# Right operands of a cross layer: by pick matmuls, or by broadcast DMA and ScalarE copies

## The diff under test

The pick matrices, the pick matmuls and the high and low copies of x and y are gone. SP stores y of each tile to DRAM, as it does x, and loads each right operand by a DMA that repeats rows into an SBUF buffer `right_sb`; ScalarE copies it from there into its PSUM bank at the places of `ACT_RIGHT`. All four blocks are gathered in four parts with 16 k per tile; transposes write with a stride (`k::kt`), so that y and z are evicted by one contiguous relu each and summed without partial sums; GpSimd issues six gathers in a step in place of seven. The two parts of the mixed left operand are waited for separately. The core of the diff:

```diff
-PARTS = [4, 4, 2, 2]
+PARTS = [4, 4, 4, 4]
...
-PE_RIGHT = {0: (13, 1), 1: (14, 1), 2: (0, 0), 3: (0, 0), 4: (1, 0), 5: (4, 0), 6: (7, 0), 7: (10, 0)}
+ACT_RIGHT = {0: (10, 1), 1: (12, 1), 2: (16, 1), 3: (0, 0), 4: (2, 0), 5: (4, 0), 6: (6, 0), 7: (8, 0)}
...
-START_RIGHT = {0: (0, 3), 1: (0, 5), 2: (0, 5), 3: (0, 5), 4: (1, 4), 5: (1, 6), 6: (1, 9), 7: (1, 11)}
+START_RIGHT = {0: (0, 2), 1: (0, 4), 2: (0, 5), 3: (0, 5), 4: (1, 4), 5: (1, 4), 6: (1, 8), 7: (1, 8)}
...
-    done = [min(len(todo), 2 * x if x < 2 else 7 * x - 5 if x < 14 else 93 + 25 * (x - 14) // 4) for x in (s, s + 1)]
+    done = [min(len(todo), 2 * x if x < 2 else 8 * x - 6 if x < 4 else 6 * x + 2) for x in (s, s + 1)]
...
+        def put_right_x(queue, t, g):
+            queue.dma_start(right_sb[:, g, :],
+                            x_dram[t % LEFTS, RIGHT[g][1], 0:V, :].unsqueeze(1).broadcast_to([V, U, COLS])) \
+                .then_inc(landed[g], 16)
...
+        def put_right_y(queue, t, g):
+            b = RIGHT[g][1]
+            queue.dma_start(right_sb[:, g, :],
+                            y_dram[t % 2, V * b:V * (b + 1), :].unsqueeze(1).broadcast_to([V, U, COLS])) \
+                .then_inc(landed[g], 16)
...
-            for t in range(TILES):
+            for s in range(-2, TILES):
+                if s >= 0:
+                    sp.wait_ge(y_ready, s + 1)
+                    if s >= 2:
+                        for g in range(NGX, NG):
+                            sp.wait_ge(landed[g], 16 * (s - 1))
+                    sp.dma_start(y_dram[s % 2], y[0:HID, s % 2, :]).then_inc(y_saved, 16)
+                    sp.wait_ge(y_saved, 16 * (s + 1))
+                    for g in range(NGX, NG):
+                        if s:
+                            sp.wait_ge(right_in[g], s)
+                        put_right_y(sp, s, g)
+                t = s + 2
+                if t >= TILES:
+                    continue
...
+                sp.dma_start(x_dram[slot, :, 0:V, :], x_full[:]).then_inc(x_saved, 16)
...
+                    sp.dma_start(x_dram[slot, :, V:, :], x_dram[slot, :, U:U + SHIFTS - 1, :]).then_inc(x_wrapped, 16)
+                    for g in (0, 1, 3):
+                        sp.wait_ge(right_in[g], t)
+                        put_right_x(sp, t, g)
+                    for a in range(NA):
+                        put_left(sp, t, a)
+                for b in range(NBX):
+                    put_left_mix(sp, t, b)
+                sp.wait_ge(x_wrapped, 16 * (t + 1))
+                if t:
+                    sp.wait_ge(right_in[2], t)
+                for b in range(NBX):
+                    put_right_mix(sp, t, b)
...
-                    last = nc.tensor.transpose(right[0:F, ROWS_BANK, k * ns:(k + 1) * ns],
+                    last = nc.tensor.transpose(right[0:F, ROWS_BANK, k::kt],
...
-            def make_right(s, g):
...
-                nc.tensor.matmul(right[:, bank, :], pick[:, PICK_OF[RIGHT[g][1]], :], src, start=True, stop=True) \
-                    .then_inc(right_in[g], 1)
...
-            def low_x(t):
-                dve.wait_ge(x_hi, t + 1)
-                nc.vector.tensor_tensor(xs[HID:HID + F, t % 2, :], right[0:F, ROWS_BANK, :],
-                                        xs[0:F, t % 2, :].bitcast(F32), ALU.subtract).then_inc(x_lo, 1)
-
-            def low_y(t):
-                dve.wait_ge(y_hi, t + 1)
-                dve.wait_ge(y_full, t + 1)
-                nc.vector.tensor_tensor(ys[HID:P, t % 2, :], acc0[0:HID, :], ys[0:HID, t % 2, :].bitcast(F32),
-                                        ALU.subtract).then_inc(y_lo, 1)
...
+                sum_over_k(y[HID:P], ns, h_in[HID:P, 0, at:at + ns]).then_inc(summed0, 1)
...
-                nc.scalar.copy(xs[0:F, t % 2, :], right[0:F, ROWS_BANK, :]).then_inc(x_hi, 1)
+
+            def take_right(s, g):
+
+                bank = BANK[g]
+                of = s if g < NGX else s - 1
+                act.wait_ge(landed[g], 16 * (of + 1) * (NBX if RIGHT[g][1] == "mix" else 1))
+                if g < NGX:
+                    if bank == ROWS_BANK:
+                        act.wait_ge(x_stored, 2 if s <= 1 else min(s + 2, TILES))
+                    if s >= 2:
+                        act.wait_ge(multiplied, MULT[s - 1, LAST[g + NGX]] + 1)
+                    elif s == 1:
+                        act.wait_ge(multiplied, MULT[0, LAST[g]] + 1)
+                else:
+                    if bank == ROWS_BANK and s == 1:
+                        act.wait_ge(x_stored, 3)
+                    if s < TILES:
+                        act.wait_ge(multiplied, MULT[s, LAST[g - NGX]] + 1)
+                    else:
+                        act.wait_ge(multiplied, MULT[s - 1, LAST[g]] + 1)
+                nc.scalar.copy(right[:, bank, :], right_sb[:, g, :]).then_inc(right_in[g], 1)
...
             def relu0(t):
                 act.wait_ge(contracted, max(DONE[t, j] for j in range(NP0)))
                 if t >= 2:
-                    act.wait_ge(right_in[NG - 1], t - 1)
-                nc.scalar.activation(ys[0:HID, t % 2, :], acc0[0:HID, :], ACT.Relu, bias=bias0[0:HID]) \
-                    .then_inc(y_hi, 1)
-                if t >= 2:
                     act.wait_ge(summed0, t // 2)
-                kt = tile_place(t)[2]
-                nc.scalar.activation(y[HID:P, t % 2, :].rearrange("p (b k) -> p k b", k=kt),
-                                     acc0[HID:P, :].rearrange("p (k b) -> p k b", k=kt), ACT.Relu,
-                                     bias=bias0[HID:P]).then_inc(y_direct, 1)
-                act.wait_ge(y_hi, t + 1)
-                nc.scalar.activation(acc0[0:HID, :], acc0[0:HID, :], ACT.Relu, bias=bias0[0:HID]).then_inc(y_full, 1)
+                    act.wait_ge(y_saved, 16 * (t - 1))
+                nc.scalar.activation(y[:, t % 2, :], acc0[:], ACT.Relu, bias=bias0[:]).then_inc(y_ready, 1)
 
             def relu1(t):
                 act.wait_ge(contracted, max(DONE[t + 1, j] for j in range(NP0, NP)))
                 if t >= 2:
                     act.wait_ge(summed1, t // 2)
-                kt = tile_place(t)[2]
-                nc.scalar.activation(z[:, t % 2, :].rearrange("p (b k) -> p k b", k=kt),
-                                     acc1[:].rearrange("p (k b) -> p k b", k=kt), ACT.Relu,
-                                     bias=bias1[:]).then_inc(z_ready, 1)
+                nc.scalar.activation(z[:, t % 2, :], acc1[:], ACT.Relu, bias=bias1[:]).then_inc(z_ready, 1)
...
+            put_left(act, 0, 1)
+            put_right_x(act, 0, 1)
+            for a in (3, 5):
                 put_left(act, 0, a)
-            put_mix(act, 0, 2)
+            for g in (0, 1, 3, 2):
+                take_right(0, g)
...
+                for g in range(NG):
+                    for t in (s, s + 1):
+                        if 1 <= t <= (TILES - 1 if g < NGX else TILES) and right_place(t, g) == (s, j):
+                            take_right(t, g)
```

More of the change, by code:

```diff
@@ L70 @@
 ACT_RELU1 = 3
-DVE_LOW_X = 16
-DVE_LOW_Y = 13
 DVE_SUM0 = 6
 DVE_SUM1 = 9
-START_RIGHT = {0: (0, 3), 1: (0, 5), 2: (0, 5), 3: (0, 5), 4: (1, 4), 5: (1, 6), 6: (1, 9), 7: (1, 11)}
+START_RIGHT = {0: (0, 2), 1: (0, 4), 2: (0, 5), 3: (0, 5), 4: (1, 4), 5: (1, 4), 6: (1, 8), 7: (1, 8)}
 START_ROWS_2 = (1, 5)
 START_X_2 = (1, 6)
-START_LOW_X_2 = (1, 8)
 START_RELU0 = (1, 2)
-START_LOW_Y = (1, 4)
 def right_place(t, g):
-    at, ahead = PE_RIGHT[g]
+    at, ahead = ACT_RIGHT[g]
     return START_RIGHT[g] if t == 1 else (t - ahead, at)
@@ L96, in x_place @@
     return START_X_2 if t == 2 else (t - 2, ACT_X)
-def low_x_place(t):
-    return START_LOW_X_2 if t == 2 else (t - 2, DVE_LOW_X)
 def relu0_place(t):
     return START_RELU0 if t == 0 else (t, ACT_RELU0)
[L107 to L111, removed]
 def tile_place(t):
@@ L175 @@
 DONE = contraction_counts()
-PARTS_TO_FINISH = sum(1 for m, _ in PART_LIST if PARTS[m] < 4)
 def build(nc, ids, bases, dense, table, w0_plain, w0_split, w1_plain, w1_split, b0, b1, wt1, bt1, wt2, bt2, wt3,
-          pick_c, factors_c, out):
+          factors_c, out):
     with ExitStack() as ctx:
@@ L201, in build @@
         ident = sb("ident", [P, P], F32)
-        pick = sb("pick", [P, NPICK, P], F32R)
-        xs = sb("xs", [P, 2, COLS], F32R)
         x_full = sb("x_full", [F, COLS], F32)
         left = sb("left", [P, LEFTS * SLOTS, COLS], F32)
+        right_sb = sb("right_sb", [P, NG, COLS], F32)
         y = sb("y", [P, 2, COLS], F32)
-        ys = sb("ys", [P, 2, COLS], F32R)
         z = sb("z", [P, 2, COLS], F32)
@@ L214, in build @@
         w_lo = sb("w_lo", [P, N0S + N1S, C], F32R)
-        sums0 = sb("sums0", [P, TILES // 2, P], F32)
-        sums1 = sb("sums1", [P, TILES // 2, P], F32)
         bias0 = sb("bias0", [P, 1], F32)
@@ L231, in build @@
         y_out = z[0:1, 0, :]
-        pick_f = sums1[:, 0:NPICK, :]
         flat = prod[:].rearrange("p r e c -> p (r e c)")
@@ L252, in build @@
         left_two = sem("left_two")
```

(130 more changed lines are left out.)

## The program it belongs to

```python
e = jnp.stack([tbl_f[ids[:, f]] for f in range(48)], axis=1)   # B=512, F=48, K=32
x0 = jnp.transpose(e, (0, 2, 1)); xk = x0                        # [B, K, F]
for i, (W, b) in enumerate(((W0, b0), (W1, b1))):                # C = 128
    cross = jnp.einsum('bkf,bkg->bkfg', x0, xk).reshape(B, K, F * xk.shape[2])
    z = relu(jnp.einsum('bkc,cd->bkd', cross, W) + b)
    if i == 0: xk, direct = jnp.split(z, 2, axis=2)              # 64 + 64
    else:      direct = z
    results.append(direct)
z = jnp.concatenate(results, axis=2).sum(axis=1)
h = jnp.concatenate([z, dense_ctx], axis=1)
h = relu(h @ W_top1 + b_top1); h = relu(h @ W_top2 + b_top2); y = h @ W_top3
```

## Where the time went without the edit

| | |
|---|---|
| time, median of 3 (range) | 971.33 us (970.56 to 971.96) |
| profiled execution, its own time | 971.45 us |
| its span in the profile | 969.6 us |
| busy: TensorE (PE), VectorE (DVE), GpSimd (POOL), ScalarE (ACT) | 919.7, 872.8, 800.6, 543.9 us |
| DMA over the span | 72.73 MB, 75 GB/s |

### Profiler output for the unedited kernel

One profiled execution on the slowest core, in us unless ns is written; L12 is line 12 of the kernel. 1 busy time (PEld: TensorE's weight loads), 2 busy tenths in 40 slices (PEclk: granted clock), 3 DMA queues, 4 the chain that ended last, 5 costly groups with the idle time before them and its releaser, 6 DMA issues.

```text
span 969.6 us, 10631 instructions
## 1 busy us (share of the span) xinstructions
PE 919.7 (95%) x3624; PEld 633.0 (65%) x3624; DVE 872.8 (90%) x788; ACT 543.9 (56%) x586; POOL 800.6 (83%) x455
## 2 busy tenths in 40 slices
PE   0469999999999999999999999999999999999988
PEld 0346667766766766776766766666667766667654
DVE  4349999999999999999999999999999999999980
ACT  1236655655655656565666665656666656565642
POOL 7668999999999999999889998898899866766741
PEclk9989999999999999999999999999999999999999
DMA  4616213343321333333123433333233423213000
GB/s 151 152 35 162 66 40 83 84 92 84 91 63 47 72 83 92 84 85 90 47 54 80 99 84 84 82 71 63 59 78 84 98 80 79 65 43 86 1 0 7
DMA packets 68518, 72.73 MB, mean 75 GB/s; under 512 B 34209, under 2 KB 37537, under 8 KB 68210
## 3 DMA queue, kind: packets, MB, share of 16 engines
q1 hardware_dynamic: 61042, 67.94, 28.0%
q0 software_dynamic: 6144, 3.16, 2.1%
q10 hardware_dynamic: 1280, 0.97, 0.4%
HBM read 65.74 MB, written 3.15 MB: 71 GB/s over the span
## 4 chain that ended last, share of the span: by engine, by line
PE 91%; DMA 2%; DVE 2%; POOL 2%; issue 1%; SPq 1%; ACT 1%; POOLq 0%; ACTq 0%; DVEq 0%
PE acc L478 27%; PE acc L489 18%; PE acc L500 18%; PE acc L490 17%; PE right L458 6%; PE right L433 3%; POOL grouped L382 1%; DVE prod L662 1%; DMA x_dram<-x_full 1%; PE right L542 1%; SPq L307 1%; DMA left<-x_dram 1%; PE pprod L550 0%; PE acc L550 0%; DVE prod_lo L667 0%
## 5 line engine op out<-in xcount | busy, mean ns | idle before, releaser
L390 POOL TENSOR_TENSOR prod_lo<-prod,prod_hi 128x1024 fp32r<-128x1024 f32 x256 | 612.4, 2400 | 111.9 <-ACT prod_hi L722 107.7
L662 DVE TENSOR_TENSOR prod<-right,left 128x1024 f32<-128x1024 f32 x416 | 490.9, 1218 | 35.2 <-PE right L458 20.4
L722 ACT CAST prod_hi<-prod 128x1024 fp32r<-128x1024 f32 x256 | 266.9, 1055 | 163.3 <-DVE prod L662 163.0
L489 PE MATMUL acc<-prod_hi,w_hi 128*128 128x512 f32 x768 | 303.5, 395 | 13.4 <-issue 7.3
L478 PE MATMUL acc<-prod,w_full 128*128 128x512 f32 x640 | 303.3, 596 | 3.4 <-DVE prod L662 2.3
L500 PE MATMUL acc<-prod_lo,w_hi 128*128 128x512 f32 x768 | 302.0, 474 | 0.0
L490 PE MATMUL acc<-prod_hi,w_lo 128*128 128x512 f32 x768 | 301.5, 393 | 0.0
L382 POOL DMA_INDIRECT grouped<-in_tables,idx x192 | 187.1, 974 | 35.5 <-issue 26.0
L500 PEld LDWEIGHTS acc<-prod_lo,w_hi 128*128 128x128 f32 x768 | 144.9, 189 | 93.9 <-issue 75.1
L478 PEld LDWEIGHTS acc<-prod,w_full 128*128 128x128 f32 x640 | 121.2, 190 | 95.0 <-issue 78.1
L489 PEld LDWEIGHTS acc<-prod_hi,w_hi 128*128 128x128 f32 x768 | 144.8, 189 | 50.4 <-issue 12.7
(11 more groups left out here) (48 smaller groups left out, 259.8 us busy)
## 6 DMA issues: line engine op xcount, KB each, us to landing
left<-x_dram SPq DMA_DIRECT2D x189, 256.0 KB, 3.6
left<-x_dram SPq DMA_DIRECT2D x95, 80.0 KB
grouped<-in_tables,idx POOLq DMA_INDIRECT x192, 2.4
x_dram<-x_full SPq DMA_DIRECT2D x32, 96.0 KB, 1.9
prod<-in_w_split SPq DMA_DIRECT2D x2, 1024.0 KB, 5.5
rows<-grouped SPq DMA_DIRECT2D x8, 192.0 KB, 4.2
rows<-grouped SPq DMA_DIRECT2D x30, 48.0 KB, 3.4
left<-x_dram ACTq DMA_DIRECT2D x3, 256.0 KB, 4.4
```

Source lines behind the costliest of these rows:

```text
L390: nc.gpsimd.tensor_tensor(prod_lo[:, n % SPLIT_RING], prod[:, RING_NO[s, j] % RING], prod_hi[:, n % SPLIT_RING].bitcast(F32), ALU.subtract) \
L489: nc.tensor.matmul(acc, w_hi[:, 2 * w + e, :], hi, start=(j in (0, NP0) and e == 0), stop=False)
L662: nc.vector.tensor_tensor(prod[:, n % RING], r, two, ALU.mult).then_inc(multiplied, 1)
L722: nc.scalar.copy(prod_hi[:, n % SPLIT_RING], src).then_inc(hi_ready, 1)
```

## On the chip

Slower: a run takes 3.7% more time than it did.

The changed kernel takes 1006.91 us (median of 4, 1003.12 to 1013.81) against 971.64 us before: ratio 1.0369, 95% interval 1.0309 to 1.0429. The forecast was 937 us.

What follows compares the result with a forecast made beforehand. TensorE was taken to bound the kernel, busy all 200 us from 300 to 500 us at clock 1.00. Sum: 971 - 62 (pick matmuls) + 7 (16-k tiles) + 8 (stalls) + 13 (start) = 937 us, range 920 to 960.

Steps and rivals of the forecast that it cites:

- steady tiles should hide it: Round trip of y through DRAM: it has ten products, some 15 us, so outside the start it should cost nothing.
- 0.25 us of stalls per tile, 8 us: TensorE, VectorE and GpSimd lie within 5% per tile, so 0.25 us of stalls per tile was added, 8 us.
- The strongest way to slower: One queue with some twenty transfers a tile delivers late, ScalarE waits in order; tile 28.5 us, about 990 us; slower 0.10.
- Removing the pick matmuls: TensorE, L458: the pick matmuls hold 6.4% of 969.6 us on the chain; 62 us go, 1.94 us a tile.
- The tile forecast: TensorE's time per tile shrinks by 1.94 us to some 26.2 us.
- VectorE at 25.4 us a tile: VectorE works 26.7 us in a tile; without the two low parts, estimated at 1.3 us, it keeps 25.4 us.
- GpSimd, forecast at about 25 us: GpSimd's work per tile after the change: about 25 us.
- ScalarE, at some 19: ScalarE loses three evictions and gains eight copies per tile: some 19 us of 26, off the path.
- The ScalarE copy: Each new ScalarE copy of a right operand takes about 0.58 us, like the x_full copy.
- DMA at about 160 GB/s: DMA doubles, by about 2.2 MB per tile, to about 160 GB/s, a rate the start already shows.
- The start, charged with 13 us: At the start two tiles' right operands join a loaded queue and the first y has almost no lead: 13 us.
- the sixteen tiles changed to 16 k as forecast: TensorE: making the last sixteen tiles 16-k ones adds 0.42 us to each, about 7 us.

## Afterwards

### Why the prediction was wrong

**The main cause.** The changed kernel took 1006.9 us because the embedding rows that TensorE transposes for every second tile arrived late. SP issues every transfer of the loop in one ordered list, and the change put the store of y, the wait for it and the four y loads ahead of the row transfers. With only the row transfers moved to the head of the step, ahead of the wait for y, the same work took 938.2 us, 3.4% faster than before the change. The lateness cost the difference, 69 us. The profiles show where it went; TensorE in the changed kernel (span 1003.8 us) and with the rows moved (936.0 us):

```profile
PE 892.1 (89%) x3496; PEld 609.9 (61%) x3496; DVE 819.6 (82%) x715; ACT 571.2 (57%) x746; POOL 799.2 (80%) x455
```

```profile
PE 869.1 (93%) x3496; PEld 594.0 (63%) x3496; DVE 819.4 (88%) x715; ACT 571.3 (61%) x746; POOL 799.6 (85%) x455
```

It was idle for 111.7 us against 66.9, 45 us more, and busy 23 us longer with the same 3496 matmuls, because the matmuls behind a stall ran at a lower granted clock (a mean of 0.96 from 100 to 900 us, 1.00 with the rows moved). Together 68 us, the difference of the spans. Between 100 and 900 us all 47 us of idle stand in 14 waits for rows; 5 us of idle are left there with the rows moved. That lateness needs no help from the new traffic was shown the other way round: in the old kernel, holding back the rows alone, until TensorE had done the last product ahead of their transposes, added 61 us.

**The step that failed** is "steady tiles should hide it", said of the round trip of y through DRAM, and with it the term "0.25 us of stalls per tile, 8 us". The prediction followed y to its consumer, ten products on, and found slack; for y itself that held (0.6 us waited for its loads). It did not follow what stands behind y in SP's list, and put that wait at nothing. The rows have a nearer deadline: y is evicted at pair 9 and the transposes stand at pair 13, four products later. At one stall of the trace TensorE ran out of work 8.2 us after y was ready, while the list needed 2.4 us for the y store, 2.5 us for the y loads' issue, 2.0 us until the last row issue, and 4.2 us for its landing, 11 us. The order was in the diff. The stall term was 8 us and measured 70 (47 idle from 100 to 900 us, and the 23 by which the busy time exceeds that with the rows moved).

**The strongest way to slower** that the prediction gave (the one queue delivers late, ScalarE waits in order with its casts behind, a tile takes 28.5 us, about 990 us in all) named the right place and the wrong victim. ScalarE waited 2.9 us for the new operands between 100 and 900 us; TensorE waited for rows, a transfer that the change had only pushed back. That its tile came close, 28.7 us in the mean (y stores on the chain at 180.83 and 870.45 us, 24 tiles apart), is luck.

**What held, point by point.**
- Removing the pick matmuls: forecast 62 us on the chain, 1.94 us a tile. A tile of 16 k took 28.18 us before and takes 26.35 us without a stall, so 1.83 us less a tile, 59 us over 32 tiles. The tile forecast was 26.2 us. In the run with the rows moved (chain: start us, us, what), 177.87 - 151.52 = 26.35:

```profile
151.52 1.72 PE acc L477 x4
...
177.87 1.72 PE acc L477 x4
```

- VectorE at 25.4 us a tile: with the rows moved it was busy 193.21 of 200 us, and that share of 26.35 is 25.5 us. GpSimd, forecast at about 25 us, took 24.8 (188.59 of 200), ScalarE, at some 19, took 17.5 (132.53 of 200). The ScalarE copy, forecast at 0.58 us by the eviction of x, took 590 ns. This is the page's row of the changed kernel:

```profile
L683 ACT COPY right<-right_sb 128x512 f32<-128x512 f32 x256 | 150.9, 590 | 34.0 <-DMA right_sb<-x_dram 29.1
```

- DMA at about 160 GB/s: 166 GB/s at share 0.64 between 300 and 500 us once the rows were moved, with TensorE fully busy. The traffic itself was not the limit.
- The start, charged with 13 us: TensorE's busy time times mean clock in the first 100 us was 56.89 x 0.97 = 55 us before, 40.30 x 0.91 = 37 us after, and 42.20 x 0.93 = 39 us with the rows moved. So it cost about 16 to 18 us. This is the stretch before the change (length, busy PE, PEld, DVE, ACT, POOL, then PEclk, DMA share, GB/s):

```profile
0.00:100.00 100.00, 56.89 (x235) 37.65 (x235) 58.31 (x56) 35.88 (x40) 70.63 (x56) 0.97 0.48 121
```

- So the sum's other terms were right within 3 to 5 us each, with errors that in part cancel, and 937 us is the time of this change with the rows ahead of y (938.2 us). With the measured sizes (pick matmuls, the sixteen tiles changed to 16 k as forecast, start, stalls), -59 + 7 + 16 + 5 = -31 us with the rows moved (measured -33), and -59 + 7 + 16 + 70 = +34 us for the changed kernel (measured +35).

The Trainium skill's page "TensorE: Matmul & The Clock Gate", section "HAM oscillation — how this bites in real kernels", describes a DMA wait in every tile that sends TensorE back to its slow clock, so that the next tile starts cold. The trace agrees in kind: 0.43 us in place of 0.23 us a matmul behind a stall from 536.3 to 539.4 us. The Trainium skill's page "DMA: Bandwidth & Descriptors", section "Rules for kernel authors", says that spreading transfers over issuing engines only saves issue time; no run here spreads the loop's transfers, but the order of issue in one engine was worth 69 us with the same bytes.

### What to carry to other kernels

When a wait is added to an engine's ordered list, look at everything that stands behind it and check each item against its own deadline, not only the new data against its consumer. An in-order DMA issuer with several streams should issue first what is ready and due soonest, and wait for round trips last. A stall of TensorE of some microseconds can cost more than its idle time (here 23 us beside 45): price the slower matmuls behind it too.

### What the runs showed of the hardware that was not expected

- The clock's share of a stall. After about 3 us without work (536.3 to 539.4 us) the following matmuls went at first at 0.23 us and then at 0.43 us a step, at a granted clock of 0.50 from 542 to 545 us, TensorE's lower level (1.2 in place of 2.4 GHz), and a mean of 0.79 over 8 us. In the whole kernel the low clock cost 23 us beside 45 us of idle. Waits of at most 0.8 us did not show it: the old kernel, with its rows held back by so little that TensorE waited no longer than that, kept its mean granted clock of 0.996.
- Loads queued ahead of a transfer can delay its landing as well as its issue: a 48 KB row transfer took a median of 4.0 us from issue to landing behind the four 256 KB loads of y, and 2.1 us when it was issued ahead of them.
- DMA went from 76 to 166 GB/s between 300 and 500 us once the rows were moved, with SP still issuing the loop's loads and stores in one list; TensorE stayed saturated, and the mean share of the 16 DMA engines was 0.64.
